# A mixture-of-experts kernel whose last expert of the first loop writes finished rows instead of an accumulating transfer

## The chip, the cores and the metric

The kernel runs on one core of one Trainium2 chip. The metric is device time in microseconds (us), the median of several runs. A core has TensorE (PE, matrix products; PEld are its weight loads), VectorE (DVE), ScalarE (ACT), GpSimd (POOL, which here only issues indirect transfers) and SyncE (SP, which issues plain transfers), and 16 DMA engines that move data between HBM and the on-chip memory. The engines run side by side and wait for each other by semaphores.

## What is computed

The inputs are x (1354 x 512), adj (1354 x 1354), one graph-convolution weight, and eight experts. Cut to what matters:

```python
x = x + (adj @ (layernorm(x) @ weight) + bias)
z = layernorm(x)
for _ in range(2):                                  # LOOPS
    zn = rmsnorm(z, norm_w)
    combine = combine_weights(zn, w_macro, w_micro) # [tokens, 8], two experts per token
    h = silu(einsum('td,efd->tef', zn, w1))
    y = einsum('tef,edf->ted', h, w2)
    z = z + einsum('ted,te->td', y, combine)
return x + z
```

Each token goes to two of the eight experts, so each expert adds its weighted y to some of the rows of z.

## The kernel before

**Stages.** The graph convolution runs first (to about 150 us of the trace). It leaves z as rows of 513 values in HBM (512 of z and one of the row's rms), in two copies: zg[0], from which the first loop reads, and zg[1], to which the first loop adds. Then come two loops (L = 0 and 1) of eight experts; k counts experts over both loops, so k = 7 is the last expert of the first loop, and `E` is 8.

**One expert.** A list of tokens per expert is found on DVE (`find`, `found`), in three tiles of 128 (`M` = 3; a fourth and further tiles are an overflow path). POOL fetches the rows of the three tiles by index into `xin` (`gather`, line 446) and the combine weights into `wsel`. DVE scales them (`scale`, line 1180), TensorE turns them (`turn_x`), ACT and DVE split them into a high and a low part. TensorE makes the hidden product into `h_ps` (lines 890 to 892) and the second product into `y_ps` (lines 929 to 931), one after the other for tiles 0, 1 and 2. For each tile `take_y` (line 1214, DVE) multiplies `y_ps` by the combine weight into `y_out`, and POOL issues an indirect transfer that adds `y_out` to the rows of zg[1] in HBM (`add`, line 450, semaphore `s_add`). In the second loop the same `add` goes to `out`.

**Between the loops.** SP waits until all 24 adds have landed (`s_add`), then loads zg[1] as eleven tiles into `z_in`, which lies in the tensor hT (line 396, semaphores `s_zin`). TensorE turns each tile (`turn_z`, line 715), makes the routing logits (line 752), DVE ranks and counts them, and POOL fetches the rows of expert 8. POOL also adds the eleven tiles of `z_in` to `out`. Meanwhile TensorE is given filler products that compute nothing (`idle`, line 733): 42 of them before the first `turn_z`, which start when `y_out` of the last tile has been taken, and a few between the later steps.

**What sets the order.** Every engine's program is written out by hand; an engine does its instructions in the order in which they stand, and waits where a semaphore wait stands. POOL's order within an expert is: rows of the next expert, combine weights of the next expert, wait for the adds of the expert before, the overflow path, and the three adds.

Of the kernel before, what the change touches and what calls it, by code (L numbers as in the profile page):

```python
# [22 lines left out]
def adj_ffn_program(nc, N, x, adj_t, gnn_w, gnn_b, norm_w, w_route, w1, w2, out):  # L23
    D = x.shape[1]
    n_tiles = x.shape[0] // P
    last_rows = N - (n_tiles - 1) * P
    E, _, _, F = w1.shape
# [11 lines left out]
    M = 3  # L39
# [5 lines left out]
    with ExitStack() as ctx:  # L45
# [116 lines left out]
        y_ps = psum("y_ps", [P, 2, 512])  # L162
# [153 lines left out]
        def _(sp):  # L316
# [75 lines left out]
            for L in range(LOOPS):  # L392
                if L > 0:
                    sp.wait_ge(s_add, 16 * M * E)
                    for i in range(n_tiles):
                        sp.dma_start(z_in[:, i * D:(i + 1) * D], zg[L][i * P:(i + 1) * P, 0:D]
                                     ).then_inc(s_zin[i], 16)
                    for q, tiles in enumerate(groups):
                        sp.wait_ge(s_rr, q + 1)
                        n = n_tiles * L + tiles[0]  # L400
                        sp.dma_start(zg[L][tiles[0] * P:(tiles[-1] + 1) * P, D:D + 1].rearrange("(t p) o -> p (t o)", p=P),
                                     rrms[:, n:n + len(tiles)]).then_inc(s_rst, 16)
                sp.wait_ge(s_ct, NQ * (L + 1))
                sp.dma_start(ct[L], CT[:]).then_inc(s_ctst, 16)
                sp.wait_ge(s_ctst, 16 * (L + 1))
                sp.dma_start(total[:], ct[L][:, TOK - 1:TOK].rearrange("e o -> o e")).then_inc(s_tot, 16)

                def load_counts(e):
                    sp.dma_start(cb[:, e % 3, :], ct[L][e].partition_broadcast(P)).then_inc(s_cb[e % 3], 16)

                for t in range(M):
                    sp.wait_ge(s_xin[t], 16 * (E * L + 1))
                for e in (1, 0, 2):
                    load_counts(e)
                if L == 0:
                    store_sum(n_tiles - 1)
                sp.wait_ge(s_wts, L + 1)
                sp.dma_start(wt[L][0:TOK, :].rearrange("(i p) e -> p i e", p=P), wts[:]).then_inc(s_wst, 16)
                for e in range(E):
                    k = E * L + e  # L420
                    if k + 1 < E * LOOPS:
                        for c in range(CH):
                            sp.wait_ge(s_w2l, CH * k + c + 1)
                            load_w2(k + 1, c)
                    if 1 <= e and e + 2 < E:
                        sp.wait_ge(s_yt, M * (k - 1) + 1)
                        load_counts(e + 2)
                    if k + 2 < E * LOOPS:
                        for c in range(CH):
                            sp.wait_ge(s_w1l, CH * (k + 1) + c + 1)  # L430
                            load_w1(k + 2, c)
# [12 lines left out]
        def _(pool):  # L444
# [4 lines left out]
            def add(rows, index, src, ready):  # L449
                pool.indirect_dma_start(rows, bass.IndirectOffsetOnAxis(ap=index, axis=0), src, None,  # L450
                                        compute_op=ALU.add).then_inc(ready, 16)

            def token(k, t):
                return idx[:, k % 3, t:t + 1]
# [13 lines left out]
            for L in range(LOOPS):  # L468
# [14 lines left out]
                for e in range(E):  # L483
# [20 lines left out]
                    if k >= 1:  # L504
                        pool.wait_ge(s_add, 16 * M * k)
                        if L > 0 and e == 0:
                            pool.wait_ge(s_zout, 16 * n_tiles)

                    def over(g):
                        pool.wait_ge(s_oyt, g)  # L510
                        pool.sem_inc(s_begun)
                        if L == 0:
                            add(zg[1], idx_ov[:, 0:1], y_ov[:], s_oadd)
                        else:
                            add(out, idx_out_ov[:, 0:1], y_ov[:, 0:D], s_oadd)
                        pool.wait_ge(s_oadd, g * 16)
                        pool.nop().then_inc(s_oend, 1)
# [14 lines left out]
                    start = overflow(pool, L, e, start, first_over, more_over)  # L532
                    for t in range(M):
                        pool.wait_ge(s_yt, M * k + t + 1)
                        if L == 0:
                            add(zg[1], token(k, t), y_out[:, t, :], s_add)
                        else:
                            pool.wait_ge(s_add, 16 * (M * k + t))
                            add(out, idx_out[:, k % 3, t:t + 1], y_out[:, t, 0:D], s_add)
                        if t == 0 and e + 1 < E:  # L540
                            gather_over(L, k + 1, start)
# [170 lines left out]
        def _(pe):  # L712
# [136 lines left out]
            for L in range(LOOPS):  # L849
                first = E * L  # L850
                if L > 0:
                    pe.wait_ge(s_yt, M * first)
                    pe.wait_ge(s_w1l, CH * (first + 1))
                    idle(42)
                    for i in range(n_tiles + 1):
                        n = n_tiles * L + i
                        if i < n_tiles:
# [83 lines left out]
        def _(dve):  # L941
# [234 lines left out]
                        route_a(0, q)  # L1176

            def scale(k, t):
                dve.wait_ge(s_xin[t], 16 * (k + 1))
                dve.scalar_tensor_tensor(out=xin[:, t, 0:D], in0=xin[:, t, 0:D], scalar=xin[:, t, D:D + 1],  # L1180
                                         in1=w_norm[:], op0=ALU.mult, op1=ALU.mult).then_inc(s_sc, 1)

# [25 lines left out]
            def take_y(k, t):  # L1208
# [2 lines left out]
                dve.wait_ge(s_wsel[t], 16 * (k + 1))  # L1211
                if t == 0 and k >= 1:
                    dve.wait_ge(s_add, 16 * M * k)
                dve.tensor_scalar(y_out[:, t, 0:D], y_ps[:, m % 2, :], wsel[:, k % 2, t, k % E:k % E + 1], None,  # L1214
                                  ALU.mult).then_inc(s_yt, 1)

            def find_over(k, start):

# [164 lines left out]
```

## Time and profile before

| | us |
|---|---|
| median of 3 runs | 796.41 (796.37 to 796.5) |
| the profiled execution, its own time | 797.23 |
| the span of its trace | 795.4 |
| TensorE busy in the span | 766.0 (96%) |
| VectorE busy | 541.2 (68%) |
| POOL busy | 254.0 (32%) |

The profiled execution took 1.83 us more than its span, and 0.82 us more than the median of the runs. Times in the rows are microseconds from the span's start. A span in a timeline is the instruction's start and its length; in brackets stands how long the engine was idle before it, and what ended that idle time. "To landing" is the time from the start of the issue of a transfer until its data has arrived.

### The profile page before, as it was taken

The page shows a single profiled execution, that of the slowest core. Times are in us where ns is not written, and L with a number is a line of the kernel's source. Part 1 is how long each engine was busy: PE and PEld are TensorE (multiplying, and loading weights), DVE is VectorE, ACT ScalarE, POOL GpSimd, SP SyncE. Part 2 cuts the span into 40 slices and gives each one's busy share as a digit, 9 for nine tenths or more (in the row PEclk, how much of TensorE's full clock was granted, in tenths as well). Part 3 has the DMA queues.
Part 4 walks back from the last instruction along what each step waited for, and adds up shares of the span by engine and source line. Part 5 has one row for each costly group of instructions (what it writes and reads, how often), then busy time and mean ns, then how long its engine had stood idle before and what let it go on. Part 6 is the DMA issues. An engine that isn't in the chain of part 4 may idle for free.

```text
span 795.4 us, 11089 instructions
## 1 busy us (share of the span) xinstructions
PE 766.0 (96%) x3955; PEld 672.1 (84%) x3955; DVE 541.2 (68%) x1032; ACT 340.4 (43%) x591; POOL 254.0 (32%) x196
## 2 busy tenths in 40 slices
PE   7999999999999999999999998999999999999994
PEld 5778788778989899898989786998989888989893
DVE  8836756679777786877775347869677458677730
ACT  4424433434435454453645272544435334536430
POOL 0000000016452634426250271544262235362601
PEclk9999999999999999999999999999999999999998
DMA  7765464846766777676675694677665367765313
GB/s 258 157 210 179 179 215 146 291 137 210 205 177 153 188 201 192 214 178 174 148 185 167 159 208 109 200 171 226 173 180 162 81 165 230 182 174 144 70 15 40
DMA packets 56471, 136.28 MB, mean 171 GB/s; under 512 B 14336, under 2 KB 14336, under 8 KB 56400
## 3 DMA queue, kind: packets, MB, share of 16 engines
q1 hardware_dynamic: 39904, 101.22, 38.5%
q0 software_dynamic: 15920, 33.09, 22.8%
q10 hardware_dynamic: 576, 1.05, 0.4%
q8 instruction: 41, 0.67, 0.3%
q14 instruction: 30, 0.25, 0.1%
HBM read 108.40 MB, written 26.94 MB: 170 GB/s over the span
## 4 chain that ended last, share of the span: by engine, by line
PE 83%; DVE 7%; DMA 4%; issue 2%; ACT 2%; POOL 0%; POOLq 0%; ACTq 0%; DVEq 0%; SPq 0%
PE h_ps L890 11%; PE h_ps L892 10%; PE h_ps L891 10%; PE y_ps L931 10%; PE y_ps L930 10%; PE y_ps L929 10%; PE y_ps L720 4%; PE y_ps L722 4%; PE y_ps L721 4%; PE xt_ps L715 3%; PE y_ps L733 2%; PE h_ps L752 2%; DVE W L951 1%; DMA out<-y_ov,idx_out_ov 1%; DMA xin<-z_rows,idx 1%
## 5 line engine op out<-in xcount | busy, mean ns | idle before, releaser
L890 PE MATMUL h_ps<-area,W 128*128 128x384 f32 x512 | 171.5, 335 | 1.9 <-DVE area L951 1.3
L892 PE MATMUL h_ps<-area,W 128*128 128x384 f32 x512 | 171.2, 334 | 0.0
L891 PE MATMUL h_ps<-area,W 128*128 128x384 f32 x512 | 171.2, 334 | 0.0
L446 POOL DMA_INDIRECT xin<-z_rows,idx x48 | 60.1, 1251 | 346.8 <-DVE idx L1013 166.4
L951 DVE TENSOR_TENSOR W<-raw,W 128x1024 fp32r<-128x1024 f32 (+1 forms) x132 | 157.0, 1203 | 12.6 <-ACT W L546 12.4
L546 ACT CAST W<-raw 128x1024 fp32r<-128x1024 f32 (+1 forms) x132 | 130.4, 1035 | 80.0 <-PE y_ps L931 78.9
L929 PE MATMUL y_ps<-W,hT 128*128 128x512 f32 x384 | 151.9, 396 | 0.0
L931 PE MATMUL y_ps<-W,hT 128*128 128x512 f32 x384 | 150.3, 391 | 0.0
L930 PE MATMUL y_ps<-W,hT 128*128 128x512 f32 x384 | 150.0, 391 | 0.0
L610 ACT ACTIVATE tmp<-h_ps 128x384 f32<-128x384 f32 x128 | 63.0, 492 | 110.3 <-PE h_ps L892 108.1
L951 DVE TENSOR_TENSOR hT<-tmp,hT 128x384 fp32r<-128x384 f32 x128 | 72.0, 562 | 55.6 <-ACT hT L611 55.0
L890 PEld LDWEIGHTS h_ps<-area,W 128*128 128x128 f32 x512 | 96.1, 188 | 3.6 <-DVE area L951 1.8
L891 PEld LDWEIGHTS h_ps<-area,W 128*128 128x128 f32 x512 | 96.1, 188 | 0.5
L892 PEld LDWEIGHTS h_ps<-area,W 128*128 128x128 f32 x512 | 96.1, 188 | 0.0
L931 PEld LDWEIGHTS y_ps<-W,hT 128*128 128x128 f32 x384 | 72.1, 188 | 15.2
L930 PEld LDWEIGHTS y_ps<-W,hT 128*128 128x128 f32 x384 | 72.2, 188 | 14.1
L929 PEld LDWEIGHTS y_ps<-W,hT 128*128 128x128 f32 x384 | 72.2, 188 | 13.9
L1214 DVE TENSOR_SCALAR y_out<-y_ps,wsel 128x512 f32<-128x512 f32 x48 | 35.8, 746 | 66.2 <-PE y_ps L931 66.2
L546 ACT CAST area<-xt_ps 128x512 fp32r<-128x512 f32 x50 | 28.0, 588 | 119.7 <-PE xt_ps L715 119.7
L1202 DVE TENSOR_SCALAR_CACHE_REDUCE junk<-cb,slot_f 128x1408 f16<-128x1408 f16 (+2 forms) x42 | 64.6, 1538 | 0.0
L446 POOL DMA_INDIRECT wsel<-combine,idx x48 | 59.4, 1238 | 14.6 <-issue 14.6
L450 POOL DMA_INDIRECT out<-y_out,idx_out x24 | 40.6, 1694 | 70.0 <-DMA out<-y_out,idx_out 33.8
(174 smaller groups left out, 1031.7 us busy)
## 6 DMA issues: line engine op xcount, KB each, us to landing
raw<-w SPq DMA_DIRECT2D x128, 512.0 KB, 5.1
raw<-adj_t SPq DMA_DIRECT2D x11, 704.0 KB, 4.3
z_rows<-zbuf SPq DMA_DIRECT2D x22, 256.5 KB, 3.5
cb<-counts SPq DMA_DIRECT2D x16, 352.0 KB, 5.1
raw<-x SPq DMA_DIRECT2D x11, 256.0 KB, 3.0
half<-x SPq DMA_DIRECT2D x11, 256.0 KB, 2.6
out<-half SPq DMA_DIRECT2D x11, 256.0 KB, 3.9
hT<-z_rows SPq DMA_DIRECT2D x11, 256.0 KB, 4.5
```

What stands on the lines that cost most here:

```text
L446: pool.indirect_dma_start(dst, None, rows, bass.IndirectOffsetOnAxis(ap=index, axis=0)).then_inc(ready, 16)
L450: pool.indirect_dma_start(rows, bass.IndirectOffsetOnAxis(ap=index, axis=0), src, None, compute_op=ALU.add).then_inc(ready, 16)
L546: act.copy(dst, src).then_inc(ready, 1)
L610: act.activation(tmp[:, fb % 2, :], h_ps[:, fb % 3, 0:MT], ACT.Silu)
L890: pe.matmul(dst, w1_part(0, kd, fb), xT[0][:, kd, :], start=(kd == 0), stop=False)
L891: pe.matmul(dst, w1_part(0, kd, fb), xT[1][:, kd, :], start=False, stop=False)
L892: mm = pe.matmul(dst, w1_part(1, kd, fb), xT[0][:, kd, :], start=False, stop=(kd == KD - 1))
L929: pe.matmul(dst, ah, w2_part(0, kf), start=(kf == 0), stop=False)
L930: pe.matmul(dst, ah, w2_part(1, kf), start=False, stop=False)
L931: mm = pe.matmul(dst, al, w2_part(0, kf), start=False, stop=(kf == KF - 1))
L951: dve.tensor_tensor(dst, src, hi.bitcast(F32), ALU.subtract).then_inc(ready, 1)
L1202: ins = dve.tensor_scalar(junk[:, t, t * P:], cb[:, k % E % 3, t * P:], slot_f[:, t:t + 1], float(t * P), ALU.is_le, ALU.add, accum_out=cn ...
```

## The change

For k = 7 alone, three things change. POOL, after the adds of expert 6 have landed, fetches the three tiles of rows a second time, now from zg[1], unscaled and with all that the earlier experts added, into `xin`. DVE's `take_y` becomes one instruction with three inputs, `y_ps` times the combine weight plus `xin`. POOL then writes these finished rows to zg[1] with a plain indirect transfer (`put`) where it had added. The counts of the waits on `s_xin` are raised to match. And TensorE's fillers ahead of the second loop go from 42 to 36.

```diff
+            def put(rows, index, src, ready):
+                pool.indirect_dma_start(rows, bass.IndirectOffsetOnAxis(ap=index, axis=0), src, None
+                                        ).then_inc(ready, 16)
...
+                    if k + 1 == E:
+
+                        for t in range(M):
+                            pool.wait_ge(s_xt, M * (k + 1))
+                            gather(xin[:, t, :], zg[1], token(k, t), s_xin[t])
+
...
                         pool.wait_ge(s_yt, M * k + t + 1)
-                        if L == 0:
+                        if k + 1 == E:
+                            put(zg[1], token(k, t), y_out[:, t, :], s_add)
+                        elif L == 0:
                             add(zg[1], token(k, t), y_out[:, t, :], s_add)
...
                     pe.wait_ge(s_w1l, CH * (first + 1))
-                    idle(42)
+                    idle(36)
...
             def scale(k, t):
-                dve.wait_ge(s_xin[t], 16 * (k + 1))
+                dve.wait_ge(s_xin[t], 16 * (k + 1 + k // E))
...
-                dve.tensor_scalar(y_out[:, t, 0:D], y_ps[:, m % 2, :], wsel[:, k % 2, t, k % E:k % E + 1], None,
-                                  ALU.mult).then_inc(s_yt, 1)
+                w = wsel[:, k % 2, t, k % E:k % E + 1]
+                if k + 1 == E:
+                    dve.wait_ge(s_xin[t], 16 * (k + 2))
+                    dve.scalar_tensor_tensor(out=y_out[:, t, 0:D], in0=y_ps[:, m % 2, :], scalar=w,
+                                             in1=xin[:, t, 0:D], op0=ALU.mult, op1=ALU.add).then_inc(s_yt, 1)
+                else:
+                    dve.tensor_scalar(y_out[:, t, 0:D], y_ps[:, m % 2, :], w, None, ALU.mult).then_inc(s_yt, 1)
```

On POOL, at the start of what expert 7 does there. The last adds of expert 6 come first (with the overflow fetches, xin_ov and wsel_ov, between them), then the wait for all of its adds (y_added) and the overflow test. Before:

```order
L450 DMA z_rows<-y_out,idx 1920x513 [waits y_taken]
L462 REGISTER_ALU
L446 DMA xin_ov<-z_rows,idx_ov 128x513 [waits overflow_tokens_found]
L446 DMA wsel_ov<-combine,idx_ov 128x8
L450 DMA z_rows<-y_out,idx 1920x513 [waits y_taken] x2
L291 TENSOR_LOAD table [waits y_added]
L291 ISA x2
L297 COMPARE_AND_BRANCH
```

and after the change:

```order
L446 DMA xin_ov<-z_rows,idx_ov 128x513 [waits overflow_tokens_found]
L446 DMA wsel_ov<-combine,idx_ov 128x8
L450 DMA z_rows<-y_out,idx 1920x513 [waits y_taken] x2
L446 DMA xin<-z_rows,idx 128x513 [waits xin_turned,y_added]
L446 DMA xin<-z_rows,idx 128x513 [waits xin_turned] x2
L291 TENSOR_LOAD table
L291 ISA x2
L297 COMPARE_AND_BRANCH
```

Three fetches now stand between the adds of expert 6 and the overflow test of expert 7; the wait for those adds was there before and now stands ahead of the fetches. At the end of expert 7, ahead of the eleven adds to `out`, the three transfers stand where they stood, issued by `put` (line 454) in place of `add` (line 450).

On TensorE, at the end of the first loop and the start of the second (h_ps, y_ps and xt_ps are banks that products go to, W holds weights, hT here z_in), before:

```order
L931 MATMUL y_ps<-W,hT 128x512
L733 MATMUL y_ps<-W 128x512 [waits w1_lo_made,y_taken]
L733 MATMUL y_ps<-W 128x512 x41
L715 MATMUL xt_ps<-ident,hT 128x128 [waits zT_copied,z_loaded0]
L715 MATMUL xt_ps<-ident,hT 128x128 x3
L733 MATMUL y_ps<-W 128x512 x2
L715 MATMUL y_ps<-ident,hT 128x128 [waits zT_copied,z_loaded1]
```

and after:

```order
L943 MATMUL y_ps<-W,hT 128x512
L745 MATMUL y_ps<-W 128x512 [waits w1_lo_made,y_taken]
L745 MATMUL y_ps<-W 128x512 x35
L727 MATMUL xt_ps<-ident,hT 128x128 [waits zT_copied,z_loaded0]
L727 MATMUL xt_ps<-ident,hT 128x128 x3
L745 MATMUL y_ps<-W 128x512 x2
L727 MATMUL y_ps<-ident,hT 128x128 [waits zT_copied,z_loaded1]
```

Six fillers fewer stand ahead of the first turned tile; nothing else moved on TensorE.

On DVE, the instructions after the overflow path of expert 7 (the low parts of expert 8's weights W, then `take_y` for the three tiles), before:

```order
L951 TENSOR_TENSOR W<-raw,W 128x1024 [waits w1_hi_made] x4
L1214 TENSOR_SCALAR y_out<-y_ps,wsel 128x512 [waits y_added,wsel_loaded0,y_summed]
L1214 TENSOR_SCALAR y_out<-y_ps,wsel 128x512 [waits wsel_loaded1,y_summed]
L1214 TENSOR_SCALAR y_out<-y_ps,wsel 128x512 [waits wsel_loaded2,y_summed]
L951 TENSOR_TENSOR W<-raw,W 128x1024 [waits w2_hi_made] x4
```

and after:

```order
L963 TENSOR_TENSOR W<-raw,W 128x1024 [waits w1_hi_made] x4
L1229 SCALAR_TENSOR_TENSOR y_out<-y_ps,wsel,xin 128x512 [waits y_added,xin_loaded0,wsel_loaded0,y_summed]
L1229 SCALAR_TENSOR_TENSOR y_out<-y_ps,wsel,xin 128x512 [waits xin_loaded1,wsel_loaded1,y_summed]
L1229 SCALAR_TENSOR_TENSOR y_out<-y_ps,wsel,xin 128x512 [waits xin_loaded2,wsel_loaded2,y_summed]
L963 TENSOR_TENSOR W<-raw,W 128x1024 [waits w2_hi_made] x4
```

The three stand in their old places, with the new operation and each with one more wait, on its tile of `xin`. The orders of ACT and SP are the same.

## Rows read from the trace of the kernel before

**Rows 1.** The page: the chain that ended last, by engine.

```profile
PE 83%; DVE 7%; DMA 4%; issue 2%; ACT 2%; POOL 0%; POOLq 0%; ACTq 0%; DVEq 0%; SPq 0%
```

**Rows 2.** The chain in order of time, 445 to 458 us: start, length, what.

```profile
445.60 0.77 DVE y_out L1214
446.37 0.04 issue
446.41 9.82 PE y_ps L733 x42
456.24 0.44 PE xt_ps L715 x4
```

**Rows 3.** Timeline of all engines, 445 to 458 us.

```profile
445.66 3.90 ACT L546 CAST W<-raw 128x1024 fp32r<-128x1024 f32 x4 [10.24 <-PE y_ps L931]
...
446.63 1.55 POOL L450 DMA_INDIRECT z_rows<-y_out,idx  x1 [3.89 <-DVE y_out L1214]
...
451.91 5.22 SPq L396 DMA_DIRECT2D hT<-z_rows  x11
455.48 1.55 POOL L450 DMA_INDIRECT out<-hT,every  x1 [7.29 <-DMA hT<-z_rows]
455.84 0.59 PEld L715 LDWEIGHTS xt_ps<-ident,hT 128*128 128x128 f32 x4
456.07 0.60 PE L715 MATMUL xt_ps<-ident,hT 128*128 128x128 f32 x4
```

**Rows 4.** DMA issues in 451.8 to 452.1 us: the first z_in tile, median us to landing.

```profile
hT<-z_rows SPq DMA_DIRECT2D x1, 256.0 KB, 2.7
```

**Rows 5.** Waits in 472 to 495 us: who waited for whom, total us, times, longest.

```profile
POOL xin L446 <- DVE idx L1006: 7.4, 1, 7.4
```

**Rows 6.** DMA issues of the whole span: KB each, median us to landing.

```profile
z_rows<-zbuf SPq DMA_DIRECT2D x22, 256.5 KB, 3.5
...
out<-half SPq DMA_DIRECT2D x11, 256.0 KB, 3.9
...
xin<-z_rows,idx POOLq DMA_INDIRECT x48, 3.8
...
z_rows<-y_out,idx POOLq DMA_INDIRECT x24, 5.1
```

**Rows 7.** Line 450 from 199 to 450 us: the 24 adds of the first loop.

```profile
L450 POOL DMA_INDIRECT z_rows<-y_out,idx x24: 1552/1620/2450, 200.0 to 446.6; - x24
...
DMA to landing us min/median/max: 4.7/5.1/8.0
```

**Rows 8.** DVE groups of 128x512 with shapes kept apart: busy us, mean ns.

```profile
L1180 DVE SCALAR_TENSOR_TENSOR xin<-xin,w_norm 128x512 f32<-128x512 f32 x48 | 36.4, 758 | 9.7 <-DMA xin<-z_rows,idx 9.6
L1214 DVE TENSOR_SCALAR y_out<-y_ps,wsel 128x512 f32<-128x512 f32 x48 | 35.8, 746 | 66.2 <-PE y_ps L931 66.2
...
L1160 DVE TENSOR_TENSOR half<-y_ps,half 128x512 f32<-128x512 f32 x11 | 7.6, 691 | 26.4 <-PE y_ps L722 26.3
```

**Rows 9.** Timeline of POOL and DVE around the fetches that the change adds.

```profile
413.61 1.57 POOL L450 DMA_INDIRECT z_rows<-y_out,idx  x1 [2.09 <-DVE y_out L1214]
436.67 1.56 POOL L450 DMA_INDIRECT z_rows<-y_out,idx  x1 [21.48 <-DVE y_out L1214]
...
435.64 0.75 DVE L1214 TENSOR_SCALAR y_out<-y_ps,wsel 128x512 f32<-128x512 f32 x1
440.17 0.75 DVE L1214 TENSOR_SCALAR y_out<-y_ps,wsel 128x512 f32<-128x512 f32 x1 [3.77 <-PE y_ps L931]
445.60 0.75 DVE L1214 TENSOR_SCALAR y_out<-y_ps,wsel 128x512 f32<-128x512 f32 x1 [4.69 <-PE y_ps L931]
```

**Rows 10.** The tile xin, 160 to 500 us: its 27 fetches, and their landing.

```profile
L446 POOL DMA_INDIRECT xin<-z_rows,idx x27: 948/1284/1940, 160.7 to 485.6; - x27
...
DMA to landing us min/median/max: 3.4/3.8/6.9
```

**Rows 11.** Busy time by stretch, columns as named in the first line.

```profile
core 0: us, PE busy (x) PEld busy (x) DVE busy (x) ACT busy (x) POOL busy (x), PEclk, DMA share, GB/s
...
418.00:436.00 18.00, 18.00 (x96) 16.79 (x95) 10.76 (x14) 11.09 (x19) 0.00 (x0) 1.00 0.50 154
...
456.00:475.00 19.00, 19.00 (x150) 17.08 (x149) 8.03 (x36) 12.85 (x33) 15.95 (x11) 1.00 1.07 226
```

**Rows 12.** The same by stretch, around the stretch of low TensorE clock.

```profile
476.00:477.00 1.00, 0.56 (x6) 0.39 (x6) 0.58 (x3) 0.89 (x4) 0.00 (x0) 1.00 1.05 145
...
478.00:482.00 4.00, 3.53 (x11) 2.30 (x11) 3.19 (x17) 0.15 (x1) 0.00 (x0) 0.57 0.27 32
492.00:496.00 4.00, 3.74 (x21) 3.77 (x22) 3.23 (x17) 2.52 (x5) 0.00 (x0) 1.00 0.50 189
```

**Rows 13.** The chain from 468 us: two sets of the same counting products.

```profile
471.92 0.36 PE h_ps L763 x3
...
480.71 0.52 PE lg_ps L763 x2
```

More of the change, by code:

```diff
@@ L411, in _ @@
                 for t in range(M):
-                    sp.wait_ge(s_xin[t], 16 * (E * L + 1))
+                    sp.wait_ge(s_xin[t], 16 * (E * L + 1 + L))
                 for e in (1, 0, 2):
```

## The prediction

> **What bounds the kernel now.** I read the page's chain first: 83% of what ended last is TensorE's own work [rows 1], so only what shortens TensorE's chain, or a wait in it, counts. Second, the chain in order of time around the place that the change touches. It runs from the last `take_y` of expert 7 (445.60 to 446.37) straight into the 42 fillers (446.41, 9.82 us long) and from them, without a gap, into the first turned tile at 456.24 [rows 2]. The reader is to see that no transfer stands in this stretch of the chain: the fillers end last, and the adding transfer and the loads behind it lie beside them. Third, the timeline and the landing of the first load, which say by how much they lie beside. The last add is issued at 446.63, SP issues the first load of z_in at 451.91 [rows 3], so the add took 451.91 - 446.63 = 5.28 us to land. The first tile lands 2.7 us after its issue [rows 4], at 451.91 + 2.7 = 454.61. TensorE loads its first weights from that tile at 455.84 and starts the product at 456.07 [rows 3], 0.17 us ahead of the 456.24 at which the chain puts it. The tile is thus there about 455.84 - 454.61 = 1.23 us before it is wanted. A second reading of the same landing is later: POOL, which waits for the same tile, starts at 455.48 [rows 3], only 0.36 us before TensorE's weights. I hold the first for likelier, as POOL's start holds its own wake-up as well; I keep the second as a bound.
>
> **The six fillers.** 42 of them take 9.82 us, one 0.234 us, six 1.40 us [rows 2]. They stand on the chain, so they come off it as long as the tile is there. With 36, TensorE is ready for the weights at 455.84 - 1.40 = 454.44. If the last transfer landed as late as now, the tile would come at 454.61, 0.17 us late, and by the second reading at 455.48, 1.04 us late. So nothing else need change to gain 1.40 - 0.17 = 1.23 us (by the second reading 0.36), and a landing earlier by 0.17 us (1.04) gives the whole 1.40.
>
> **The plain write in place of the add.** It counts by its landing alone, for the last tile. The 24 adds took 4.7 to 8.0 us to land, median 5.1 [rows 7]. No plain indirect write to HBM is in the trace. The nearest rows: plain writes of the same 256 KB from SP, 3.5 us (z_rows<-zbuf) and 3.9 us (out<-half), and the indirect fetch of the same rows, the other way, 3.8 us [rows 6]. From below the bound is 3.5 us; from above it is the add's own 5.28 at this place, and I know of no reason for more, as the write has one side less to read. The worst add of the loop, 8.0, was landed amid weight loads, and nothing else is under way here. I take 3.8, nearest to the row with the same row-by-row addresses. The write then lands 1.5 us earlier, the tile at 453.1, and TensorE wants it at 454.44. On the chain this is worth what it lets the fillers give, 0.17 us over the late case; the rest, 1.3 us, is slack that the change leaves unused.
>
> On the write's landing, the Trainium skill (DMA: Bandwidth & Descriptors, section on the anatomy of one DMA) says that most of a small transfer's fixed time is the receipt from the memory written, HBM being the slowest, which speaks against a gain here, since the write still ends in HBM. The nearest rows differ: the two plain writes to HBM need 3.5 and 3.9 us against the add's 5.1 [rows 6]. By the page alone the write lands like the add, at 5.28 us, and the sum falls back to the 1.23 us (or 0.36) above.
>
> **The three-input instruction on DVE.** The last `take_y` stands on the chain. The form it leaves takes 746 ns in the mean. The new one is bounded by the three-input form out of SBUF, 758 ns, and the two-tensor form that reads PSUM and SBUF, 691 ns [rows 8]. I take 750, the scalar pointer being common to old and new: no change, with -0.06 and +0.01 us for the range. The first two `take_y` have a whole y product before the next is due (4.5 us apart, [rows 9]).
>
> **The second fetch.** It adds three fetches to POOL, 0.79 MB of HBM reading, and a wait of DVE. POOL's queue: behind the fetches stand the overflow test and the three writes, the first of them at 436.67; POOL has been idle for 21.48 us then [rows 9]. The fetches wait for the adds of expert 6, the last issued at 413.61; with the longest landing of the loop (8.0) that is 421.6. Three issues of the longest kind (1.94 each, with 0.3 between) bring the third to 426.1, and the longest landing in that part (6.9, [rows 10]) to 433.0. Even that is 2.6 us before the first `take_y` at 435.64, and 12.6 us before the third. At median values they are all there by 413.61 + 5.1 + 3.2 + 3.8 = 425.7. So the wait costs nothing while DVE's first need is at 435.64; were that cover gone, each us past 435.64 would first use up the 4.5 us before TensorE wants that bank of y_ps again. The traffic falls in a stretch where the DMA engines are half busy (0.50) and TensorE is busy throughout [rows 11]. The weights being loaded then are wanted by ACT at 445.66, as its next cast of weights [rows 3]. DVE's other instructions of expert 7 aren't behind the new wait: what stands behind `take_y` 0 is `take_y` 1.
>
> **What comes behind.** From 456 to 475 TensorE is busy for all of the 19 us [rows 11] and sets the pace of the eleven tiles, so an earlier start moves all of them. Of what then ends last, POOL could be the only one that doesn't move with it, as it issues eleven adds to `out`; but it starts them when the tile lands, and it waits 7.4 us for DVE's indices afterwards [rows 5]. That slack takes any lag of 0.1 or 0.3 us. From there the second loop runs as before, only earlier.
>
> **The sum.** Against the profiled execution: span 795.4 - 1.40 = 794.0, its own time 797.23 - 1.40 = 795.83. Its time is 0.82 over the median of the runs, so the median should be 796.41 - 1.40 = 795.01. That is -0.18%, and 0.2% (1.59 us, to 794.82) is about what a measurement of this kernel can tell from no change. The forecast is therefore "within 0.2%", though below the time before.
>
> **Rivals.**
>
> A, the write lands no earlier than the add, and the tile becomes the bound. TensorE then stands idle between the 36th filler and the tile. For it: no row shows a plain indirect write, and the slack at the tile is thin. Against it: the plain writes of [rows 6]. It gives 796.41 - 1.23 = 795.18 by the first reading of the landing, 796.41 - 0.36 = 796.05 by the second.
>
> B, the clock. Of the 4 us from 478, TensorE is granted 0.57 of its clock, that is 2 x (1 - 0.57) x 4 = 3.4 us at 1.2 GHz; it fell after a second in which TensorE was busy for 0.56 us [rows 12]. There it costs little, since DVE ends last there. If such a stretch fell on the first products of expert 8, from 492 on, where the clock is 1.00 and TensorE is the bound [rows 12], half of 3.4 us, 1.7 us, would be lost: 795.01 + 1.7 = 796.7, slower than before by 0.3 us. It decides once more than 1.4 / 0.5 = 2.8 us of the low level fall on TensorE-bound work. For more than 0.2% it would need 6 us. Against it: everything from 456 on keeps its order and its gaps and only moves. The Trainium skill (TensorE: Matmul & The Clock Gate, section on what is actually happening) has the low level as the state at rest, which activity lifts; six fillers are activity taken away, and by that rule B gets its chance, with the time just given.
>
> C, the second fetch is late and DVE waits in `take_y`. Slower than before only if tile 2 is not there at 445.60 + 1.4 = 447.0; the longest rows above bring it at 433.0, so it needs 14 us more than they show. Each us past 447.0 gives one over 796.41.
>
> D, a little more than forecast: the low-clock stretch of B shrinks or moves off the two counting products at 480.71 (0.52 us, where three such took 0.36 at full clock, [rows 13]), up to 0.2 us, and the new DVE form takes 0.06 less: 795.01 - 0.26 = 794.75.
>
> That the change doesn't do what it says is A in part: the fillers would pay, not the write.
>
> **How the numbers follow.** The forecast 0.77, A 0.11, B 0.05, C 0.01, D 0.06. The predicted time is that of the forecast, 795.0. The range takes in D and A by both readings: 794.6 to 796.1, leaving out B and C and a spread of the runs of 0.1. "Faster" needs 794.82: all of D and some 0.09 of the forecast, as it lies only 0.19 us above that line, 0.15. "Slower" needs more than 798.0: C and the worst of B, 0.04. The rest, 0.81, is within 0.2%.
>
> **What would show it.** In the profile after: 36 fillers of 8.4 us that start at about 446.4 and end at 454.8, with the first turned tile directly behind, no idle time in between (A: a gap of 0.2 to 1.0 us that ends with the tile). SP's first load at about 446.6 + 3.8 = 450.4 (A: 451.9). `take_y` of expert 7 at about 0.75 us with no wait on `xin`; the three fetches at about 419 to 424. From there every start 1.4 us earlier, to the end, and the low-clock stretch at about 477 to 481 (B: it or another one past 490). I am wrong if the three-input form takes over 0.8 us, if the write needs more than 5.3 us to land, or if TensorE is idle before the first turned tile.

## The result, and the profile after

| | before | changed |
|---|---|---|
| median, 9 runs each | 796.48 (796.02 to 797.31) | 794.57 (793.88 to 795.95) |
| the profiled execution, its own time | 797.23 | 794.76 |
| the span of its trace | 795.4 | 792.9 |

The ratio is 0.9975, with a 95% interval of 0.9967 to 0.9983: 1.9 us faster, by the interval 1.35 to 2.6. The forecast was 1.40 us, 795.0, with 794.6 to 796.1; the measured median lies 0.03 us below the range.

The chain at the boundary between the loops, after the change (start, length, what), which answers to [rows 2]:

```profile
445.75 0.76 DVE y_out L1229
446.52 0.04 issue
446.56 8.46 PE y_ps L745 x36
455.02 0.44 PE xt_ps L727 x4
```

The timeline of the same stretch, which answers to [rows 3]:

```profile
445.75 0.75 DVE L1229 SCALAR_TENSOR_TENSOR y_out<-y_ps,wsel,xin 128x512 f32<-128x512 f32 x1 [4.69 <-PE y_ps L943]
...
446.78 0.96 POOL L454 DMA_INDIRECT z_rows<-y_out,idx  x1 [4.46 <-DVE y_out L1229]
...
450.62 5.52 SPq L396 DMA_DIRECT2D hT<-z_rows  x11
454.19 1.61 POOL L450 DMA_INDIRECT out<-hT,every  x1 [6.45 <-DMA hT<-z_rows]
454.63 0.59 PEld L727 LDWEIGHTS xt_ps<-ident,hT 128*128 128x128 f32 x4
454.86 0.60 PE L727 MATMUL xt_ps<-ident,hT 128*128 128x128 f32 x4
```

The reader is to see three things. The fillers are six fewer and still run into the first turned tile without a gap; from the last `take_y` to that tile's product it is now 454.86 - 445.75 = 9.11 us, and was 456.07 - 445.60 = 10.47: 1.36 us less. The write is issued in 0.96 us where the add took 1.55, and it has landed after 450.62 - 446.78 = 3.84 us where the add needed 5.28. (In the seven other profiles with the add, below, it needed 4.7 to 4.9 us at this place: the 5.28 is the longest of eight.) The instruction with three inputs takes 0.75 us, as the old one did.

The three second fetches, on POOL:

```profile
419.10 1.30 POOL L446 DMA_INDIRECT xin<-z_rows,idx  x1 [3.76 <-DMA z_rows<-y_out,idx]
420.70 1.74 POOL L446 DMA_INDIRECT xin<-z_rows,idx  x1 [0.30 <-issue]
422.75 0.95 POOL L446 DMA_INDIRECT xin<-z_rows,idx  x1 [0.30 <-issue]
```

They start where expected. They took 5.7 to 7.0 us to land, so that the last was there by 422.75 + 7.0 = 429.8 at the latest, 6 us before the first `take_y` at 435.79, which doesn't wait for them.

So the boundary gave 1.36 us, and the span is shorter by 2.5. The rest shows when both traces are cut at landmarks. The stretches are: the start of the first `take_y` of all; from there to the last `take_y` of expert 7; from that to the first turned tile (the boundary); to the first `take_y` of expert 8; from that to DVE's y of the overflow tile of expert 11 (`y_ov`, the only overflow tile that this input has; the recorded texts call it expert 12's, counting from one); over the overflow tile to the `take_y` that had to wait for its end, the second of expert 11; to the last `take_y` of all; and the tail to the span's end.

| us | start | to expert 7's last | boundary | to expert 8's first | to y_ov | overflow | to the last | tail | span |
|---|---|---|---|---|---|---|---|---|---|
| before | 196.93 | 248.67 | 10.47 | 61.52 | 111.02 | 17.03 | 138.62 | 11.15 | 795.4 |
| changed | 197.15 | 248.60 | 9.11 | 61.60 | 111.02 | 16.04 | 138.64 | 10.78 | 792.9 |

Over the overflow tile 0.99 us went, and 0.37 in the tail; the other stretches together give back 0.25. Neither place is touched by the change. What lies on the chain over the overflow tile is one accumulating transfer to `out`. Before:

```profile
630.20 8.78 DMA out<-y_ov,idx_out_ov
...
641.15 2.57 DMA wsel_ov<-combine,every
```

and in the changed kernel:

```profile
629.07 8.04 DMA out<-y_ov,idx_out_ov
...
639.28 2.32 DMA wsel_ov<-combine,every
```

The add of the overflow tile lands 0.74 us sooner, and the fetch behind it 0.25.

### The profile page after: what moved, and what is told of

Same layout as the page of the kernel before. It is cut to its first block, busy times and chain, and to the rows that moved or that the text cites. A ratio compares the mean times of both kernels' runs of the same rounds, so it can differ in the third digit from the quotient of the medians.

```text
span 792.9 us, 11082 instructions
## 1 busy us (share of the span) xinstructions
PE 766.1 (97%) x3949; PEld 671.7 (85%) x3949; DVE 540.9 (68%) x1032; ACT 340.4 (43%) x591; POOL 256.3 (32%) x199
## 4 chain that ended last, share of the span: by engine, by line
PE 83%; DVE 7%; DMA 4%; issue 2%; ACT 2%; POOL 1%; POOLq 0%; SPq 0%; DVEq 0%; ACTq 0%
PE h_ps L902 11%; PE h_ps L903 11%; PE h_ps L904 11%; PE y_ps L943 10%; PE y_ps L942 10%; PE y_ps L941 10%; PE y_ps L732 4%; PE y_ps L734 4%; PE y_ps L733 4%; PE xt_ps L727 3%; PE y_ps L745 2%; PE h_ps L764 2%; DVE W L963 1%; DMA out<-y_ov,idx_out_ov 1%; DMA xin<-z_rows,idx 1%
## 5 line engine op out<-in xcount | busy, mean ns | idle before, releaser
L446 POOL DMA_INDIRECT xin<-z_rows,idx x51 | 64.1, 1256 | 354.1 <-DVE idx L1025 172.9
L1232 DVE TENSOR_SCALAR y_out<-y_ps,wsel 128x512 f32<-128x512 f32 x45 | 33.6, 746 | 60.3 <-PE y_ps L943 60.3
```

The lines of the kernel that those rows point to most:

```text
L446: pool.indirect_dma_start(dst, None, rows, bass.IndirectOffsetOnAxis(ap=index, axis=0)).then_inc(ready, 16)
```

## The experiments

The questions were three. Is the boundary's gain that of the fillers (theory F), or of the write in place (W)? Is the gain beyond the boundary, 0.5 us in the medians, real (R), or spread of runs (N)? Later texts split R by its cause: V, the second fetch or the changed POOL program; W2, the write in place of the add; P, something in the program as built that no single edit accounts for. And does the write in place pay once more fillers go?

Ratios below are to runs of the kernel before on the same chip, with 95% intervals. On the chips of the experiments that kernel ran at medians of 796.8 to 797.9 us, and single runs of a kernel spread over 1 to 5 us. The runs are called e1 to e18.

**Fillers alone (e1).** The kernel before, with

```diff
-                    idle(42)
+                    idle(36)
```

> The kernel before with 36 fillers in place of 42 and nothing else changed. Theory F (the six fillers are the gain, the write in place only adds slack): TensorE is ready at about 454.4, the first z_in tile lands at 454.6 as before, the boundary between the loops is shorter by 1.2 us, 1.4 if the tile is a little earlier. By the later reading of the landing only 0.4 us, with an idle gap of 1 us ahead of the first turned tile. Theory W (the write in place itself shortens the chain, the fillers only follow it): at most 0.4 us faster. Time 795.1 to 795.3 by F, about 796.1 by W.

Ratio 0.9980 (0.9968 to 0.9992). The chain and the timeline at the boundary:

```profile
445.68 0.76 DVE y_out L1214
446.45 0.04 issue
446.49 8.46 PE y_ps L733 x36
454.95 0.44 PE xt_ps L715 x4
```

```profile
446.71 1.55 POOL L450 DMA_INDIRECT z_rows<-y_out,idx  x1 [3.89 <-DVE y_out L1214]
446.81 4.63 DVE L951 TENSOR_TENSOR W<-raw,W 128x1024 fp32r<-128x1024 f32 x4 [0.38 <-ACT W L546]
451.48 5.38 SPq L396 DMA_DIRECT2D hT<-z_rows  x11
454.56 0.59 PEld L715 LDWEIGHTS xt_ps<-ident,hT 128*128 128x128 f32 x4
454.79 0.60 PE L715 MATMUL xt_ps<-ident,hT 128*128 128x128 f32 x4
454.94 1.55 POOL L450 DMA_INDIRECT out<-hT,every  x1 [6.67 <-DMA hT<-z_rows]
```

With the accumulating transfers untouched the boundary is 454.79 - 445.68 = 9.11 us, to the hundredth that of the changed kernel. The add landed in 4.77 us this time, and the tile was in time. TensorE loads weights from the tile 0.4 us before POOL, which waits for the same tile, starts: the later reading of the landing, by POOL's start, is out.

**The write in place alone (e2).** The changed kernel, with

```diff
-                    idle(36)
+                    idle(42)
```

> The changed kernel with 42 fillers as before: second fetch, three-input instruction and write in place alone. Theory F: no change, 796.4 to 796.5, since 42 fillers end at 456.3 whatever lands earlier; the write should still land in about 3.8 us in place of 5.3, and SP's loads start about 1.4 us earlier. Theory R (the 0.5 us by which the changed kernel was faster than its six fillers come from the write or the fetch): 0.5 us faster, 795.9 to 796.0. Theory N (those 0.5 us are the spread of transfers that land on the chain elsewhere, the overflow add of the second loop and the last add): no change.

Ratio 0.9985 (0.9973 to 0.9997). The boundary is 10.50 us (before the change 10.47). The write landed in 3.8 us and lay idle behind the fillers:

```profile
446.82 0.96 POOL L454 DMA_INDIRECT z_rows<-y_out,idx  x1 [4.46 <-DVE y_out L1229]
446.93 4.63 DVE L963 TENSOR_TENSOR W<-raw,W 128x1024 fp32r<-128x1024 f32 x4 [0.38 <-ACT W L558]
450.68 5.65 SPq L396 DMA_DIRECT2D hT<-z_rows  x11
454.29 1.61 POOL L450 DMA_INDIRECT out<-hT,every  x1 [6.51 <-DMA hT<-z_rows]
456.07 0.59 PEld L727 LDWEIGHTS xt_ps<-ident,hT 128*128 128x128 f32 x4
```

So for the boundary F holds in full, and W falls. Yet the ratio is 1.2 us under 1, which F and N don't give.

**Six more fillers gone, with the write (e3).** The changed kernel with `idle(30)`.

> The changed kernel with 30 fillers. In the changed kernel SP's first load is issued at 450.6 and its tile, 2.7 us later, is there at 453.3, while TensorE's first weights from it are loaded at 454.63. Six fillers fewer put TensorE's readiness at 453.2. Theory F: 1.3 us under the changed kernel, a gap of 0 to 0.2 us ahead of the first turned tile. By the later reading of the landing (POOL starts at 454.19): 0.4 us under it. About 793.3 or 794.2.

Ratio 0.9950 (0.9932 to 0.9968). The boundary is 7.80 us, 1.31 less than with 36 fillers, and here the tile has come to be what ends last, by little:

```profile
447.04 7.09 PE L745 MATMUL y_ps<-W 128*128 128x512 f32 x30 [0.84 <-DVE y_out L1229]
447.26 0.96 POOL L454 DMA_INDIRECT z_rows<-y_out,idx  x1 [4.46 <-DVE y_out L1229]
...
451.29 5.36 SPq L396 DMA_DIRECT2D hT<-z_rows  x11
454.03 0.42 PEld L727 LDWEIGHTS xt_ps<-ident,hT 128*128 128x128 f32 x4 [0.32 <-DMA hT<-z_rows]
```

454.03 - 451.29 = 2.74 us is the landing seen by TensorE itself: the 2.7 of [rows 4] was right.

**The changed kernel again (e4),** on the same chip as these three.

> The changed kernel again, for the size of its gain beside the others on one chip. Theory N (1.4 us are the fillers, the rest spread): 1.3 to 1.5 us under before. Theory R: 1.9 us under before, and e2 accounts for the 0.5.

Ratio 0.9962 (0.9946 to 0.9977), boundary 9.15 us, overflow 16.14. Again more than the 1.36 us.

**Thirty fillers with the add (e5).** The kernel before with `idle(30)`.

> The kernel before (accumulating transfers, no second fetch) with 30 fillers. It prices the write in place where the tile ends last. Theory F: the last add lands 4.8 to 5.3 us after its issue, the tile 2.74 us later, so that the stretch from the last take_y of expert 7 to the first turned tile is 1.03 + 4.8 to 5.3 + 2.74 = 8.6 to 9.1 us, against 7.80 with the write in place and 30 fillers and 9.11 with either and 36. An idle gap of 1 to 1.5 us stands ahead of the first turned tile. Theory R (the write is worth something beside the landing): the same stretch, but the whole time a further 0.5 to 1 us above the changed kernels.

Ratio 0.9974 (0.9962 to 0.9987). Now both transfers stand on the chain, where the fillers stood:

```profile
446.87 0.76 DVE y_out L1214
447.63 0.27 issue
447.90 4.73 DMA z_rows<-y_out,idx
452.63 0.02 issue
452.65 2.60 DMA hT<-z_rows
455.25 0.04 issue
455.29 0.66 PE xt_ps L715 x4
```

The boundary is 8.42 us, 0.62 more than with the write. This is what the write in place is worth at the boundary, and from which point: with 36 fillers nothing, with 30 about 0.6 us. It is read from one profile of each kind; the times of e5 and of the write with 30 fillers were taken on different chips and can't tell it. In this profile a further wait came up behind it, POOL waiting 6.5 us until one of the stores of the rms values had landed, where it had waited for DVE's indices; the stretch to expert 8 took 61.99 us at full clock.

```profile
POOL xin L446 <- DMA z_rows<-rrms: 6.5, 1, 6.5
```

**The write alone a second time (e6), and the changed kernel again (e8),** in one set.

> The changed kernel with 42 fillers a second time, beside the kernel before on this chip. On the chip of its first runs it was 0.15% under before although its chain has the same length up to expert 8. Theory N (spread of runs): within 0.1% of before. Theory R: again 0.1 to 0.2% under before.

> The changed kernel once more, as the fourth of this set, so that the gain has its size on this chip and its profile gives a further sample of the stretches off the change: take_y of expert 0, 16.0 to 17.0 us over the overflow tile, 10.7 to 11.1 us for the tail. Theory N: 1.4 us under before, and what a single profile shows beyond that lies in these stretches. Theory R: 1.9 us or more under before.

Ratios 0.9984 (0.9972 to 0.9997) and 0.9966 (0.9952 to 0.9980), boundaries 10.46 and 9.12 us. The excess over the boundary came again, about 1.3 us in both. The overflow stretch took 16.23 and 16.37 us.

**The fetch alone (e9), the kernel before as its own partner (e10), and the kernel of e3 again (e11).** In e9 the transfers of expert 7 accumulate as before, `take_y` has two inputs, and the rows fetched aren't used:

```diff
-                        if k + 1 == E:
-                            put(zg[1], token(k, t), y_out[:, t, :], s_add)
-                        elif L == 0:
+                        if L == 0:
...
-                    dve.scalar_tensor_tensor(out=y_out[:, t, 0:D], in0=y_ps[:, m % 2, :], scalar=w,
-                                             in1=xin[:, t, 0:D], op0=ALU.mult, op1=ALU.add).then_inc(s_yt, 1)
+                    dve.tensor_scalar(y_out[:, t, 0:D], y_ps[:, m % 2, :], w, None, ALU.mult).then_inc(s_yt, 1)
```

with 42 fillers.

> The kernel before (accumulating transfers, two-input take_y, 42 fillers) with the second fetch of rows for expert 7 added, and DVE waiting for it; what is fetched isn't used. So far kernels with the write in place came out some 1.1 us under what their chain ahead of expert 8 gives (on the first chip 0.5 us), kernels with the add did not. Theory V (the fetch or the changed POOL program does it): 1.1 us under before. Theory W2 (the write in the place of the add does it): as before. Theory N (nothing but spread): as before.

> The kernel before itself, unchanged, as if it were a changed one. It tells the spread of the comparison, and gives a second profile of before. By all theories the ratio is 1.000; if it comes out 0.1% or more under, then the comparison favours whatever stands second, and theory N holds for the 1.1 us.

> The changed kernel with 30 fillers again, on the chip of these runs: stretch from the last take_y of expert 7 to the first turned tile 7.8 us, 2.67 us under before by the chain. Theory N: 2.7 us under before. Theories V and W2: 3.3 to 3.8 us under.

Ratios 0.9999 (0.9989 to 1.0008), 1.0004 (0.9995 to 1.0013) and 0.9964 (0.9950 to 0.9977). The fetch costs nothing and gives nothing (V falls), the comparison doesn't favour the second kernel, and the write with 30 fillers is 2.9 us under before on a boundary that is 2.68 shorter. The five runs of e11 thus show no excess, but their interval, 1.8 to 4.0 us, would hold one, and the profile of e11 has the short overflow stretch too, 15.90 us. In e11 the fillers end last again, also with 30 of them:

```profile
446.08 7.14 PE y_ps L745 x30
453.23 0.44 PE xt_ps L727 x4
```

**One set with both kinds.** The write alone (e12), the kernel before itself (e13), the changed kernel (e14), and the fillers alone (e15), on one chip.

> The changed kernel with 42 fillers, beside the kernel before and beside that kernel as a second one, on one chip. Theory N: as before, within 0.1%. Theory W2 (the write in place is worth 0.5 to 1.1 us off the chain that the profile shows): 0.06 to 0.14% under both.

> The kernel before as its own partner, in the set of e12. It should come out at 1.000; what it is off by is the error of this set's comparisons, and e12 is to be read against it.

> The changed kernel in the same set. Theory N: 1.36 us under before (0.17%), the length by which the stretch between last take_y and first turned tile is shorter in each profile. Theory W2: 1.9 to 2.5 us under.

> The kernel before with 36 fillers in the same set. Both theories: 1.36 us under before; e14 is to be read against it: equal by theory N, 0.5 to 1.1 us lower by W2.

Ratios 0.9993 (0.9983 to 1.0002), 0.9998 (0.9989 to 1.0007), 0.9972 (0.9960 to 0.9984) and 0.9978 (0.9969 to 0.9987). With the write: 0.0005 and 0.0006 lower than without, 0.4 to 0.5 us, in both pairs, which is less than either interval can tell. The medians lie further apart, 795.86 against 796.77 and 794.84 against 795.51. The times of this set alone leave it open. All sets together don't: taking the boundary's share off each ratio, the nine comparisons of kernels with the write in the first loop alone leave an excess of 0.2 to 1.7 us, 1.0 in the mean, and the seven without any write (e1, e5, e9, e10, e13, e15, e18) -0.3 to 0.4 us. N falls.

**Where the excess lies.** Landing of the overflow add of expert 11, the stretch over it and the tail, by kind of kernel:

| kernels | profiles | overflow add lands, us | overflow stretch, mean | tail, mean |
|---|---|---|---|---|
| add, no fetch (before, e1, e5, e10, e13, e15) | 6 | 8.78, 8.09, 8.51, 8.42, 8.41, 8.46 | 16.67 | 11.05 |
| add, unused fetch (e9, e18) | 2 | 8.64, 8.59 | 16.88 | 11.06 |
| write in the first loop (changed, e2, e3, e4, e6, e8, e11, e12, e14) | 9 | 8.04, 8.21, 7.96, 7.81, 8.01, 8.02, 7.73, 7.0, 8.03 | 16.09 | 10.86 |
| write in both loops (e7, e16, e17) | 3 | 8.62, 8.36, 8.34 | 16.69 | 10.43 |

The kernels with the write in the first loop alone are 0.58 us shorter over the overflow tile and 0.2 in the tail. That is 0.8 us, most of the excess. Whether it hangs on the write, e7, e16 and e17 ask, which have the same edit for the last expert of the second loop too, with 30, 30 and 36 fillers; e18 is e9 again. Up to the overflow tile the kernels of the last row issue the same transfers as those of the row above; they differ from them only in what is written out later in the program, for the last expert of the second loop:

```diff
+                    if k + 1 == 2 * E:
+                        pool.wait_ge(s_idx, k + 1)
+                        for t in range(M):
+                            pool.wait_ge(s_xt, M * (k + 1))
+                            gather(xin[:, t, 0:D], out, idx_out[:, k % 3, t:t + 1], s_xin[t])
+                        for t in range(M):
+                            pool.wait_ge(s_xin[t], 16 * (k + 3))
...
-                            add(out, idx_out[:, k % 3, t:t + 1], y_out[:, t, 0:D], s_add)
+                            (put if k + 1 == 2 * E else add)(out, idx_out[:, k % 3, t:t + 1], y_out[:, t, 0:D], s_add)
...
-                if k + 1 == E:
-                    dve.wait_ge(s_xin[t], 16 * (k + 2))
+                if (k + 1) % E == 0:
+                    dve.wait_ge(s_xin[t], 16 * (k + 2 + k // E))
```

> The changed kernel with 30 fillers, and the same edit for the last expert of the second loop: its three tiles of rows are fetched from out (after the adds of expert 14), added on DVE, and written in place. There the end of the program waits for the landing itself: the chain of before has the second add (4.9 us), POOL's third issue and its landing. Two landings that are 1.2 to 1.4 us shorter, the first of them only until DVE's y ends last: the tail from the last take_y to the end falls from 10.7 to 11.1 us to 9.3 to 9.7. Theory F: 1.3 to 1.5 us under the changed kernel with 30 fillers, some 792.5. Rival: the fetch or the waits for it hold up the last expert, and nothing or less than nothing is gained.

> The changed kernel with 30 fillers and the edit in both loops, again. Up to the overflow tile of expert 12 it issues the same transfers as the changed kernel with 30 fillers, yet its overflow add took 8.6 us to land and 1.78 us to issue, where the nine profiles with the write in the first loop alone show 7.0 to 8.2 us and 1.77. Theory P (it hangs on the built program, as the kernels with the add show 8.1 to 8.8 us and 1.78 to 1.79): 8.4 to 8.8 again. Theory W2 (it hangs on the write in the first loop): 7.7 to 8.2, and e7 was a stray. Time by the chain: 2.7 us under before from the first boundary, 0.3 to 0.6 from the tail; by P no more than that, by W2 0.5 more.

> The same with 36 fillers. Theory P: overflow add 8.4 to 8.8 us as in e7; theory W2: 7.7 to 8.2. Time by the chain 1.36 + 0.3 to 0.6 = 1.7 to 2.0 us under before.

> The kernel before with the unused second fetch, again. Both theories: overflow add 8.4 to 8.8 us, time as before. If it lands in 7.7 to 8.2 us this time, both fall and the landing is chance from run to run.

Ratios 0.9967 (0.9953 to 0.9981), 0.9964 (0.9950 to 0.9978), 0.9973 (0.9960 to 0.9987) and 0.9997 (0.9984 to 1.0011). The overflow add, in e16:

```profile
628.11 8.36 DMA out<-y_ov,idx_out_ov
```

It goes with the kind of kernel, though not sharply (e1, with the add, shows 8.09 us, inside the range of the third row; the three profiles of the write alone lie between 7.0 and 8.2), and it doesn't follow the write in the first loop, so W2 falls and P is what is left; P names no cause. The traces tell one thing more. SP issues four loads of weights (`raw`, 512 KB each) from 0.3 us after the overflow add on, and the second of them lands within 0.25 us of the add in all twenty profiles. Start and landing of this second load before the change, in the changed kernel, and in e16:

```profile
631.65 0.33 SPq L336 DMA_DIRECT2D raw<-w  x1
raw<-w SPq DMA_DIRECT2D x1, 512.0 KB, 7.1
```

```profile
630.52 0.33 SPq L336 DMA_DIRECT2D raw<-w  x1
raw<-w SPq DMA_DIRECT2D x1, 512.0 KB, 6.8
```

```profile
629.56 0.33 SPq L336 DMA_DIRECT2D raw<-w  x1
raw<-w SPq DMA_DIRECT2D x1, 512.0 KB, 6.7
```

Before, the load is there at about 638.8 and the add at 630.20 + 8.78 = 638.98. In the changed kernel the add is there first, at 629.07 + 8.04 = 637.11, and the load at 637.3. In e16 the add is behind again, 636.47 to 636.3. It is the same in all twenty: the add lands 0.2 us ahead of the load in the nine profiles of the third row and 0.2 us behind it in the eleven others. So the kinds of kernel differ in which of the two transfers under way together ends first. What in a built program decides that is open. The add's issue on POOL takes 1.77 us in the kernels of the third row and 1.78 or 1.79 in all others, which goes with it but explains nothing.

As for the tail, the write in the second loop took 0.43 us off it (10.86 to 10.43), not the 1.3 to 1.5 expected. The end of e16's chain, where the second add used to stand with 4.5 to 4.9 us and the write now stands with 2.7, shows why:

```profile
777.42 2.73 DMA out<-y_out,idx_out
...
780.19 2.43 issue
782.62 1.19 POOLq L45
```

The second transfer is 2 us shorter, but DVE's last `take_y` ends only after it, so that the third can't be issued sooner than 782.86; and from that issue to the span's end it is 9.40 us in e7, e16 and e17 and 9.74 or 9.75 in the 17 others, whose last add lands anywhere between 4.5 and 5.0 us: the end of the program hardly hangs on that landing. The expectation for e7, that it waits for the landing itself, was wrong. With the overflow add at its slower value again the kernel ends no lower than e3 and e11.

**The best version,** by the boundary (7.8 us against 9.1) and by the lowest single ratio, is the changed kernel with 30 fillers: 0.9950 and 0.9964 in two sets on two chips, beside 0.9962, 0.9966, 0.9972 and 0.9975 for the changed kernel; the intervals overlap.

## Why the prediction was right or wrong

**What bounds the boundary: right.** The fillers ended last, the adding transfer lay beside them. e1 shows it without the rest of the change.

**The six fillers, 1.40 us: right,** 1.36 measured in the chain. With the add landing at its old time I had put a loss of 0.17 us; in e1 the add landed 0.5 us sooner and there was none, and by the 4.7 to 4.9 us of all seven other profiles with the add there would be none as a rule. The reading of the tile's landing (2.7 us) was right by e3, the later reading, kept as a bound, wrong by e1.

**The write, 3.8 us and only slack: right.** Measured 3.84; at the boundary worth nothing with 36 or 42 fillers, 0.6 us with 30. The Trainium skill (DMA: Bandwidth & Descriptors, section on the anatomy of one DMA) puts most of a small transfer's fixed time on the receipt from the memory written, by which add and write would land alike. The single pair of profiles differs by 1.4 us, but that add was the slowest of eight. Over all profiles the add of this place needs 4.8 us in the middle and the write 3.85, 0.9 less, of which 0.6 is already in POOL's issue (1.55 against 0.96): past the issue the two are only 0.3 us apart here, near to what the page would have. For the second transfer to `out` at the program's end, add and write are 4.5 to 4.9 and 2.7 us, and there the trace does not agree with landing alike. The nearest rows, plain writes and a fetch of the same size, gave the better number, 3.8.

**The three-input instruction, no change: right,** 0.75 us.

**The second fetch, free: right.** Its landings were longer than the median that I took, 5.7 to 7.0 us and not 3.8, within what the cover allowed for; e9 and e18 show it free.

**The step that failed** is "from there the second loop runs as before, only earlier", which put the rest of the chain at no change, and with it the bound under the forecast (D, 0.26 us) and the 0.1 us for the spread of runs. What came there in its place was 1.91 - 1.36 = 0.55 us in the medians and 0.99 + 0.37 - 0.25 = 1.1 us in the profiles. I had looked only at the stretch where the change is. The chain of before holds one more place where a landing counts in full, the overflow add of expert 11 with 8.78 us, and another in the tail, the second add of the last expert. The profile I argued from had the longest overflow stretch of all twenty traces, 17.03 us, where the others with the add lie between 16.29 and 16.73 without the fetch, and the changed program is of the kind in which that landing is short (8.04 us). That the excess lies there the profiles show; why an unchanged transfer lands sooner in this program stays open. D had a small slip too: two counting products at full clock take 2 x 0.36 / 3 = 0.24 us and not 0.52, so its first part is up to 0.28 us and not 0.2 [rows 13].

The miss of 0.03 us is small by luck: the forecast of 1.40 us lies inside the interval of this measurement, 1.35 to 2.6, near its end, but the repeats gained 3.0, 2.7 and 2.2 us (e4, e8, e14), and 1.40 lies outside the intervals of the first two. Had I listed every transfer on the chain with its spread, [rows 7] giving 4.7 to 8.0 us for one kind, the range would have reached lower.

**The chances.** I gave "within 0.2%" 0.81 and "faster" 0.15. The measured -0.25% is on the side of "faster", with an interval that reaches to -0.17%. The line lay 0.19 us from my forecast; with a spread of some 0.5 us that I had left out, 0.15 for "faster" was too little. How much it deserved no run here tells.

**The rivals.** A did not come: no gap before the first turned tile. With 30 fillers it comes: e5 shows the tile as the bound. B did not come: in the changed kernel the low-clock stretch stayed on DVE's work and moved with the rest, about 1.2 us earlier, and the stretch to expert 8's `take_y` is 61.60 us against 61.52. But it isn't fixed either. Three profiles from 470 to 495 us, those of e1, of e4 and of e2:

```profile
470.00:495.00 25.00, 21.33 (x125) 16.43 (x125) 18.69 (x75) 9.39 (x20) 7.43 (x6) 1.00 0.63 124
```

```profile
470.00:495.00 25.00, 22.27 (x124) 17.34 (x124) 18.55 (x74) 9.35 (x20) 6.62 (x6) 0.93 0.58 119
```

```profile
470.00:495.00 25.00, 23.63 (x125) 18.18 (x125) 17.61 (x70) 9.07 (x20) 6.87 (x6) 0.86 0.59 117
```

The granted clock (third number from the end) is 1.00, 0.93 or 0.86: over 25 us that is 2 x 25 x (1 - 0.93) = 3.5 us, or 7.0 us, at 1.2 GHz, or none, each value met both with the add and with the write, and with 30, 36 and 42 fillers. The stretch from the first turned tile to expert 8's `take_y` is 61.3 to 61.5 us in the first kind (e5 apart), 61.5 to 61.7 in the second and 62.0 to 62.3 in the third, so it goes with up to 0.9 us in a run. The Trainium skill (TensorE: Matmul & The Clock Gate, section on what is actually happening) has activity lift the clock; that fewer fillers would bring the low level more often didn't show, as e11, with 30, ran the whole stretch at 1.00 and e2, with 42, had the 7.0 us. C did not come. D was on the right side, but named the wrong places.

## What to carry to other kernels

When filler work ahead of a wait ends after the data has arrived, the fillers are the cost, and cutting them is the first thing to try; a faster transfer pays only from the point where the fillers no longer cover it. Before giving a range, go through the whole chain for transfers that stand on it, also far from the change, and put their spread into the range. One profile is a sample: here a single stretch of it was 0.4 us from the mean of its kind, and between kinds of program a stretch that no edit touched differed by 0.6.

## What was unexpected of the hardware

A plain indirect write of 128 rows of 513 values to zg[1] was issued in 0.96 to 0.99 us, an accumulating one in 1.55. For the last tile of expert 7 the write landed after 3.6 to 4.5 us (12 profiles), the add after 4.7 to 5.3 (8 profiles). For the tile before it, it was 2.9 to 3.3 us against 4.7 to 4.9. Rows of 512 values written to `out` at the program's end landed after 2.7 us, added ones after 4.5 to 5.0. One untouched accumulating transfer, under way together with weight loads, lands in 7.0 to 8.2 us in one kind of program and 8.1 to 8.8 in the others, though the programs with the write in one loop and in both issue the same transfers up to it; with it goes whether it lands 0.2 us ahead of the second of those loads or 0.2 us behind. The cause is open.
